# Graph layer and attention layer on 128 small graphs: every engine's work in another fixed order over five slots, with second buffers for probabilities, queries, keys and the halves of x1

### What is the reference?

```python
# first layer, x: (128, 128, 256), adj: (128, 128, 128)
fp = x @ fc_w.T + fc_b
logits = (fp @ q_w.T + q_b) + swapaxes(fp @ k_w.T + k_b, 2, 1)
masked = leaky_relu(logits + (1 - adj) * -1e9)          # slope 0.01
x1 = softmax(masked) @ fp + x
# second layer, 8 heads, DK = 32
q, k, v = x1 @ Wq.T + bq, x1 @ Wk.T + bk, x1 @ Wv.T + bv
a = softmax(q @ k.T / sqrt(DK) + log(clip(adj, 1e-8)))
out = (a @ v) @ Wo.T + bo
y = layer_norm(x1 + out) * gamma + beta
```

### What was edited?

All five engines run `iteration(t)` straight for t = 1 to T + 3, with no loops. A slot now holds the first projection of group t, the aggregation of group t - 1, the projections of queries and keys, the first values and the scores of pair 0 for group t - 2, the remaining attention for group t - 3, and the output projection of pair 1 for group t - 4. The orders on all engines and the order of uses of the two shared banks are new. `probs` has a buffer for each pair; QT, KT and the halves of x1 have one for each parity of the group. The first two groups' `broadcast_k` write score banks. `keep_busy` issues matmuls of the identity whose results nobody reads: 5, 5, 7, 2, 3 and 6 of them ahead of the slots, and 5 and 16 around the last pair's attention. Masking on VectorE beside GpSimd is now done for the last pair alone (for both pairs of the last group before). `scores` waits for four semaphores of drained banks instead of one.

```diff
 BANK_USES = [
-    [("K1", 0), ("Q0", 0), ("V0", 0), ("V1", 0), ("AG1", 1), ("fp1", 2), ("fp3", 2)],
-    [("K0", 0), ("Q1", 0), ("ET", 1), ("AG0", 1), ("fp0", 2), ("fp2", 2), ("kb", 2)],
+    [("K1", 2), ("Q0", 2), ("ET", 1), ("fp0", 0), ("fp2", 0), ("AG1", 1), ("kb", 0)],
+    [("K0", 2), ("Q1", 2), ("AG0", 1), ("fp1", 0), ("fp3", 0), ("V1", 3), ("V0", 2)],
 ]
 LEADING_USES = [
-    [("fp1", 0), ("fp3", 0), ("fp1", 1), ("fp3", 1), ("AG1", 0)],
-    [("fp0", 0), ("fp2", 0), ("kb", 0), ("fp0", 1), ("fp2", 1), ("ET", 0), ("AG0", 0), ("kb", 1)],
+    [("fp0", 0), ("fp2", 0), ("fp0", 1), ("fp2", 1), ("ET", 0), ("AG1", 0)],
+    [("fp1", 0), ("fp3", 0), ("fp1", 1), ("fp3", 1), ("AG0", 0)],
 ]
-WHERE = {name: (b, place, lead) for b, uses in enumerate(BANK_USES) for place, (name, lead) in enumerate(uses)}
+WHERE = {name: (b, place, lag) for b, uses in enumerate(BANK_USES) for place, (name, lag) in enumerate(uses)}
 
...
-        x1T_parts = halves_of("x1T", C, G, N)
+        x1T_parts = [halves_of("x1T0", C, G, N), halves_of("x1T1", C, G, N)]
         residT = [sb("residT0", C, G, N), sb("residT1", C, G, N)]
 
-        QT, KT = sb("QT", C, G, N), sb("KT", C, G, N)
+        QT = [sb("QT0", C, G, N), sb("QT1", C, G, N)]
+        KT = [sb("KT0", C, G, N), sb("KT1", C, G, N)]
         V = sb("V", G, D)
         neg_max = sb("neg_max", R, S * C)
         shifts = sbr("shifts", R, DK)
         shiftsT = sbr("shiftsT", S * C, N)
-        probs = sb("probs", R, S, C, N)
+        probs = [sb("probs0", R, S, C, N), sb("probs1", R, S, C, N)]
         log_sums, rinv = sb("log_sums", C, S, N), sb("rinv", C, S, N)
         OT = sb("OT", C, S, N)
         OT_parts = halves_of("OT", C, S, N)
...
+        def k_bank(u):
+
+            return s_ps[u.n] if u.n < 2 else f_ps[WHERE["kb"][0]]
...
+        SLOTS = range(1, T + 4)
...
+            def keep_busy(count, bank):
+                for _ in range(count):
+                    mm(bank[:, 0:N], ident[:, :], ident[:, :], start=True, stop=True)
...
-                pe.wait_ge(drained["Q1"], k.n + 1)
+                for name in ("K0", "K1", "Q0", "Q1"):
+                    pe.wait_ge(drained[name], k.n + 1)
                 at_least(pe, exp_ready, R * m)
+                if m == 0:
+                    pe.wait_ge(drained["kb"], 2)
...
             def attend(k, p):
 
                 m = nth(k, p)
+                if is_last(k) and p == 1:
+                    pe.wait_ge(drained["V1"], T)
+                    keep_busy(5, f_ps[WHERE["V1"][0]])
                 pe.wait_ge(drained[f"V{p}"], k.n + 1)
-                if is_last(k):
+                if is_last(k) and p == 1:
                     pe.wait_ge(OT_ready, m)
                 else:
                     at_least(pe, scaled_ready, m)
-                if k.known and m == 0:
+                if m == 0:
                     pe.wait_ge(logit_bias_ready, 1)
                     pe.wait_ge(fold_copied, 3)
-                pe.wait_ge(probs_ready, R * (m + 1))
+                if is_last(k) and p == 1:
+                    pe.wait_ge(last_masked, R // 2)
+                    pe.wait_ge(probs_ready, R * m + R // 2)
+                else:
+                    pe.wait_ge(probs_ready, R * (m + 1))
...
                 y_ps = y_bank(k, p)
                 if is_last(k) and p == 0:
-                    pe.wait_ge(drained["V1"], T)
+                    for name, _ in BANK_USES[1 - WHERE["V1"][0]]:
+                        pe.wait_ge(drained[name], T)
                 elif is_last(k):
+                    keep_busy(16, f_ps[WHERE["V1"][0]])
                     pe.wait_ge(OT_ready, PAIRS * T)
-                elif k.known and k.n == T - 2 and p == 1:
-                    pe.wait_ge(drained["Q1"], T)
...
+                if lives(t - 3):
+                    scores(Group(t - 3), 1)
+                if lives(t - 2):
+                    project(Group(t - 2), "K", wk, 1)
+                    project(Group(t - 2), "K", wk, 0)
+                if lives(t - 4):
+                    project_out(Group(t - 4), 1)
+                if lives(t - 2):
+                    project(Group(t - 2), "Q", wq, 0)
+                if lives(t - 3):
+                    transpose_shifts(Group(t - 3), 1)
+                if lives(t - 2):
+                    project(Group(t - 2), "Q", wq, 1)
+                if lives(t - 1, 1):
+                    transpose_atten(Group(t - 1))
+                if lives(t - 3):
+                    shifted_scores(Group(t - 3), 1)
+                    attend(Group(t - 3), 0)
+                if lives(t - 1, 1):
+                    aggregate(Group(t - 1), 0)
+                if lives(t - 2):
+                    scores(Group(t - 2), 0)
+                if lives(t, 2):
+                    project_x(Group(t), 0)
+                    project_x(Group(t), 1)
+                    project_x(Group(t), 2)
+                    project_x(Group(t), 3)
+                if lives(t - 3):
+                    project_out(Group(t - 3), 0)
+                if lives(t - 1, 1):
+                    aggregate(Group(t - 1), 1)
+                if lives(t - 2):
+                    transpose_shifts(Group(t - 2), 0)
+                if lives(t - 3):
+                    values(Group(t - 3), 1)
+                if lives(t, 2):
+                    broadcast_k(Group(t))
+                if lives(t - 2):
+                    shifted_scores(Group(t - 2), 0)
+                if lives(t - 3):
+                    attend(Group(t - 3), 1)
+                if lives(t - 2):
+                    values(Group(t - 2), 0)
...
+            pe.wait_ge(consts_ready, 1)
+            keep_busy(5, s_ps[3])
...
+            keep_busy(5, s_ps[3])
...
+            keep_busy(7, s_ps[3])
+            broadcast_k(Group(1))
+            keep_busy(2, s_ps[3])
+            transpose_atten(Group(0))
+            keep_busy(3, s_ps[3])
+            aggregate(Group(0), 0)
+            aggregate(Group(0), 1)
+            keep_busy(6, s_ps[3])
+            for t in SLOTS:
+                iteration(t)
...
             def upper_x1T(u):
                 act.wait_ge(drained["AG0"], u.n + 1)
                 act.wait_ge(drained["AG1"], u.n + 1)
-                fn(x1T_parts[0][:, :, :, :], x1T[u.parity][:, :, :, :], ACT.Copy).then_inc(x1T_hi_ready, 1)
+                at_least(act, filled["V1"], u.n - 1)
+                fn(x1T_parts[u.parity][0][:, :, :, :], x1T[u.parity][:, :, :, :], ACT.Copy).then_inc(x1T_hi_ready, 1)
 
             def add_out_bias(u, c):
...
+                    exp_scores(Group(t - 3), 1, 0)
+                    exp_scores(Group(t - 3), 1, 1)
+                    exp_scores(Group(t - 3), 1, 2)
+                    exp_scores(Group(t - 3), 1, 3)
+                    log_of_sums(Group(t - 3), 0)
+                    invert_sums(Group(t - 3), 0)
+                    upper_OT(Group(t - 3), 0)
+                if lives(t, 2):
+                    copy_fp(Group(t), 0)
+                    copy_fp(Group(t), 1)
+                    copy_fp(Group(t), 2)
+                    copy_fp(Group(t), 3)
+                if lives(t - 3):
+                    inverse_deviation(Group(t - 3), 0)
+                    copy_v(Group(t - 3), 1)
+                if lives(t - 1, 1):
+                    upper_x1T(Group(t - 1))
+                if lives(t - 2):
+                    exp_scores(Group(t - 2), 0, 0)
+                    exp_scores(Group(t - 2), 0, 1)
+                    exp_scores(Group(t - 2), 0, 2)
+                    exp_scores(Group(t - 2), 0, 3)
+                if lives(t - 3):
+                    log_of_sums(Group(t - 3), 1)
+                    invert_sums(Group(t - 3), 1)
 
...
+                if lives(t - 3):
+                    normalise(Group(t - 3), 0)
+                if lives(t - 2):
+                    row_max(Group(t - 2), 0, 0)
+                    row_max(Group(t - 2), 0, 1)
+                if lives(t - 3):
+                    lower_OT(Group(t - 3), 0)
+                if lives(t - 2):
+                    row_max(Group(t - 2), 0, 2)
+                    row_max(Group(t - 2), 0, 3)
+                    split_shifts(Group(t - 2), 0)
+                if lives(t - 3):
+                    mean_variance(Group(t - 3), 0)
+                if lives(t - 1, 1):
+                    make_x1T(Group(t - 1), 1)
+                if lives(t - 2):
+                    spread_shiftsT(Group(t - 2), 0)
+                if lives(t - 3):
+                    scale_rows(Group(t - 3), 0)
+                if lives(t, 1):
+                    make_logits(Group(t))
+                if lives(t - 2):
+                    clip_adj(Group(t - 2))
+                if lives(t, 1):
+                    max_logits(Group(t))
+                    leaky_relu(Group(t))
+                if lives(t - 3):
+                    normalise(Group(t - 3), 1)
 
             def lower_first(dst, src, hi_ready):
                 dve.wait_ge(hi_ready, 1)
...
             def mask_probs(k, p, r):
 
```

(142 more changed lines are left out.)

291 lines of the change are left out of this document (104 added, 187 removed).

### What does the profiler show before the change?

One profiled execution on the slowest core, in us unless ns is written; L12 is line 12 of the kernel. 1 busy time (PEld: TensorE's weight loads), 2 busy tenths in 40 slices (PEclk: granted clock), 3 DMA queues, 4 the chain that ended last, 5 costly groups with the idle time before them and its releaser, 6 DMA issues.

```text
span 940.4 us, 30849 instructions
## 1 busy us (share of the span) xinstructions
PE 903.6 (96%) x12628; PEld 797.1 (85%) x12628; DVE 701.1 (75%) x1397; ACT 601.4 (64%) x1321; POOL 692.3 (74%) x546
## 2 busy tenths in 40 slices
PE   6799999999999999999999999999999999999884
PEld 5688898888889888889888888988888888888773
DVE  3467877877777787877787787778777778777665
ACT  4466676666666666667666666667666766666552
POOL 1267787777787787778778778778777877877753
PEclk9799999999999999999999999999999999999997
DMA  4011112212201221210221220122121022211001
GB/s 168 23 47 57 47 35 69 68 58 68 67 26 58 69 69 57 69 51 30 69 69 58 68 68 25 57 68 69 58 68 55 27 69 68 64 63 36 28 31 35
DMA packets 33369, 53.86 MB, mean 57 GB/s; under 512 B 2928, under 2 KB 20848, under 8 KB 33264
## 3 DMA queue, kind: packets, MB, share of 16 engines
q1 hardware_dynamic: 33264, 52.19, 17.3%
HBM read 35.40 MB, written 16.78 MB: 55 GB/s over the span
## 4 chain that ended last, share of the span: by engine, by line
PE 94%; DVE 3%; ACT 1%; issue 1%; DMA 0%; POOL 0%; SPq 0%; DVEq 0%; ACTq 0%
PE f_ps L325 40%; PE a_ps L471 9%; PE s_ps L404 7%; PE o_ps L444 7%; PE f_ps L370 6%; PE s_ps L423 6%; PE a_ps L447 6%; PE a_ps L464 3%; PE s_ps L417 3%; PE f_ps L361 2%; PE f_ps L354 2%; PE s_ps L410 1%; DVE neg_max L782 1%; DVE probs L814 1%; ACT probs L610 0%
## 5 line engine op out<-in xcount | busy, mean ns | idle before, releaser
L986 POOL TENSOR_TENSOR probs<-probs,adj_clip 128x512 f32<-128x512 f32 x252 | 338.6, 1376 | 176.3 <-ACT probs L610 176.3
L782 DVE TENSOR_REDUCE neg_max<-s_ps 128x4 f32<-128x512 f32 x256 | 160.7, 681 | 25.1 <-PE s_ps L404 25.1
L610 ACT ACTIVATE probs<-s_ps 128x512 f32<-128x512 f32 x256 | 136.3, 605 | 43.5 <-PE s_ps L423 43.5
L444 PE MATMUL o_ps<-probs,V 128*32 128x128 f32 x2048 | 105.5, 277 | 6.0 <-DVE probs L814 3.1
L447 PE MATMUL a_ps<-probs,ones 128*32 128x128 f32 x2048 | 103.9, 274 | 0.0
L775 DVE SCALAR_TENSOR_TENSOR x1T<-f_ps,cols,xT_in 128x512 f32<-128x512 f32 x64 | 47.7, 745 | 67.9 <-PE f_ps L370 67.9
L591 ACT ACTIVATE OT_hi<-OT 128x512 fp32r<-128x512 f32 x64 | 40.4, 632 | 86.9 <-DVE OT L802 86.9
L1002 POOL TENSOR_TENSOR out_gamma<-scaled,rows 128x512 f32<-128x512 f32 x63 | 82.0, 1301 | 10.5 <-POOL out_sb L1008 3.1
L807 DVE TENSOR_TENSOR OT_lo<-OT,OT_hi 128x512 fp32r<-128x512 f32 x64 | 69.2, 1082 | 23.1 <-ACT OT_hi L591 23.0
L964 POOL TENSOR_TENSOR xT_lo<-xT_in,xT_hi 128x512 fp32r<-128x512 f32 x62 | 78.1, 1281 | 5.9 <-ACT xT_hi L561 5.9
L325 PE MATMUL f_ps<-fcw_hi,xT_hi 128*128 128x258 f32 x256 | 78.5, 307 | 3.7 <-DVE fcw_lo L931 2.0
(11 more groups left out here) (124 smaller groups left out, 2628.5 us busy)
## 6 DMA issues: line engine op xcount, KB each, us to landing
xT_in<-in_xT SPq DMA_DIRECT2D x32, 512.0 KB, 4.6
out<-out_sb SPq DMA_DIRECT2D x63, 256.0 KB, 2.2
adj_in<-in_adj SPq DMA_DIRECT2D x32, 256.0 KB, 3.1
adjT_in<-in_adjT SPq DMA_DIRECT2D x32, 256.0 KB, 2.9
w_in<-in_wT SPq DMA_DIRECT2D x1, 1024.0 KB, 8.7
fcw_nat<-in_fc_w SPq DMA_DIRECT2D x1, 256.0 KB, 3.1
fcw_in<-in_fc_wT SPq DMA_DIRECT2D x1, 256.0 KB, 4.1
rows<-in_row_vectors SPq DMA_DIRECT2D x1, 256.0 KB, 9.1
```

The lines of the kernel that those rows point to most:

```text
L444: mm(o_ps[r * DK:(r + 1) * DK, n], V[:, S * p + s, f0:f0 + DK], probs[:, r, s, o, :], start=True, stop=True)
L610: fn(probs[:, r, :, :, :], s_ps[r][:, :], ACT.Exp).then_inc(exp_ready, 1)
L782: v.tensor_reduce(neg_max[:, r, :], s_ps[r][:, :].rearrange("p (j n) -> p j n", j=S * C), AX_X, ALU.max, negate=True).then_inc(max_ready, 1)
L986: g_.tensor_tensor(probs[:, r, :, :, :], probs[:, r, :, :, :], adj_clip[:, S * p:S * (p + 1), :].unsqueeze(2).to_broadcast([P, S, C, N]), ...
```

### How fast was the old version?

| what | us |
|---|---|
| time, median of 3 | 942.09 (942.01 to 942.11) |
| the profiled execution, its own time | 942.18 |
| its span in the trace | 940.4 |
| TensorE (PE) busy | 903.6 (96%) |
| VectorE (DVE) busy | 701.1 (75%) |
| GpSimd (POOL) busy | 692.3 (74%) |
| ScalarE (ACT) busy | 601.4 (64%) |
| mean granted TensorE clock | 0.985 |

### What happened to the run time?

Run time went down by 1.2%.

The changed kernel takes 930.53 us (median of 4 runs, 929.05 to 931.97), the kernel before 942.10 us: a ratio of 0.988 with a 95% interval of 0.9863 to 0.9897, so 11.6 us faster. The profiled execution took 931.97 us with a span of 930.2 us.

The account below looks back on a forecast made before the run. The prediction took TensorE, busy 279.92 of 280 us, to set the steady pace, with gains only at the ends: 942.1 + 1 - 3 - 2 - 2 = 936 us, with 8 chances in 10 for 927 to 946 us.

Parts of the forecast that it names:

- the steady part can't gain: Steady slots: TensorE busy 279.92 of 280 us with the same matmuls, so 30 full slots unchanged, 1 us lost in stalls.
- the second buffers can't win by themselves: Steady slots: second buffers can only keep TensorE as full as it is; no gain there.
- the start gains 3 us by the clock: Start: identity matmuls keep the clock up, shortening first aggregation by 1.9 us and first projection by 2.7 us; counted 3 us.
- 2 us by filled gaps: Start: TensorE idle 5.8 of 18 us around the first aggregation; the new first slots fill perhaps 2 us.
- the end gains 2 us: End: more matmul work behind the last group's first scores fills waits; 2 us, including 1 us from last output projection's clock.
- The way to the other side: Steady slots: project_x's bank refill after copy_fp and pair 0's project_out stall TensorE 0.4 us each; about 948 us; slower 0.20.
- The sum of -7 at the ends and +1 in the slots: Whole kernel: gains of 3 and 2 us at the start, 2 us at the end, 1 us lost in the slots.

Follow-up runs that it names:

- the kernel with altered ends: Changed kernel without the 28 identity matmuls at the start, the last group's second values ahead of pair 0's output projection on TensorE: 930.44 us, ratio 0.9888.

### Why was the prediction right about the time and wrong about where it came from?

The prediction said 936 us (927 to 946), faster; the kernel took 930.53 us. Direction and range held by luck: the time fell for another reason than the one given.

**That the steady part can't gain, since TensorE is busy for 279.92 of 280 us: wrong, and this was the main term.** The prediction put it at 1 us lost. The slots, one for each group of graphs, went from 27.76 to 27.30 us, 14.8 us over 32 groups, while the busy share stayed at 100%. A busy TensorE was not at its shortest: waits of 0.1 to 0.25 us hide where the matmuls' records overlap (each is 0.27 us or longer, at a distance of 0.12 us in the first projection). The Trainium skill, "Perfetto Trace Analysis", section "Identifying the Most-Contended Engine", says that matmul busy time does not measure how close a kernel is to its limit and points to the arithmetic done against the peak and to the share of weight loads instead; the trace agrees in that between 100 and 800 us the matmuls are busy for 100% in both kernels, while the weight loads rise from 88% to 90% of the time. **The main cause of the 11.6 us is one chain on VectorE that TensorE waited for in each slot.** The shifts are the row maxima that are taken off the scores. In their making a subtraction of 128 x 16 elements took 1.3 us instead of 0.4 us while GpSimd worked (the hold). It delayed TensorE's transpose of the shifts and, through the first layer's logits, the attention output (OT) and the copy of the keys, the first queries. With the old order, old buffers and old loops kept, two edits gave 27.37 us per slot and 929.58 us against 941.39 us (ratio 0.9877, 0.9861 to 0.9894): a wait that put GpSimd's operation behind the subtraction, and q_eff, a small VectorE operation for the logits, moved ahead of the spreading of the shifts. That is 0.39 of the 0.46 us per slot. The wait alone gave 952.08 us, because the hold moved to q_eff; but TensorE's piece that waits for the shifts was 0.25 us shorter with it already, so these 0.25 us are of the hold. How the other 0.14 us divide between the two edits was not separated. In the changed kernel the hold was not put back. There the subtraction ends a microsecond ahead of its transpose, which takes 0.11 us, and the pitch is nearly the same; from this I take it that the new orders win in the steady part because the row maxima end early enough, not because TensorE has less to do.

**The rest of the steady gain, 0.07 us per slot (0.12 us by a run with the same slots and other ends), goes with one change of the array's shape less, and is not settled beyond that.** TensorE changes between full, 32-row and 32-column matmuls 11 times in a slot before and 10 times after. Adding one change to the changed kernel raised the time per slot by 0.10 us, 0.15 us at the place itself, and another order with the same number left it at 27.28 us. The Trainium skill, "TensorEngine Tiling (Array Packing)", section "Key Properties", says that a change of tiling mode drains TensorE; the runs agree, with 0.10 us for the one that was added.

**That the second buffers can't win by themselves: right.** With them alone the kernel took 941.93 us (0.9981 to 1.001 of before), 27.76 us per slot. The new order with single buffers was not run.

**That the start gains 3 us by the clock and 2 us by filled gaps: wrong in sum, open for the clock.** The first aggregation fell from 3.70 to 2.04 us as foreseen, but in the profiled execution the half clock came back at the first keys (4.63 us instead of 3.19 us). Two more kernels, in which only one step of the slot was exchanged, have the same identity matmuls, and their profiles show full clock there. The first projection of group 3 started at 62.65 us in the changed kernel, at 60.34 and 60.04 us in those two, and at 62.33 us in one execution without the 28 identity matmuls. So the identity matmuls may be worth 2 us in some executions and nothing in others. The very first projection, 5.40 us before, took 4.64, 3.66 and 3.25 us with them and 4.63 us without them, so its gain in the changed kernel's profile is not theirs. The 5 us in sum are not seen: the first attention started at 55.8 us before, and at 58.6, 56.3 and 56.0 us with the new start. What the filled gaps gave was not separated from the rest.

**That the end gains 2 us: wrong in sign.** The last output projection did gain 0.9 us (2.30 to 1.43 us). But from the first attention of the last group to the end it took 26.5 us before and 29.1 us after. The attention of the last pair started 14.8 us behind that of the pair ahead of it, 11.75 us before. Between them stood an output projection, as before, and now also the last values, their copy and five identity matmuls (1.38 us); the projection and the values ran at half clock (2.93 and 2.57 us; granted clock 0.51 from 907 to 914 us, 1.00 before). With the values put ahead of the output projection it was 12.6 us, but at full clock, and the half clock alone is worth an estimated 2.4 us by the times of these pieces at either level. So most of the 3.1 us lost goes with the clock, and what the place of the values does is open. Both ends together cost 4.6 us more beside the slots in the profiled executions (52.0 to 56.6 us), 1.7 us more in the fastest one, where the prediction had them win 7 us.

**The way to the other side, TensorE stalled by late copies at the first layer's projection (project_x), did not come.** It takes 3.03 us per slot after and 3.11 us before.

The sum of -7 at the ends and +1 in the slots came out near the measured change only because two terms were wrong in opposite directions: +4.6 and -14.8 us in the profiles. That is luck.

### What carries over to other kernels?

When an engine is busy for the whole span, take the time per slot and compare each piece of the chain with the shortest time that the same piece takes elsewhere. Here a piece that counted 0.33 us in one place and 0.11 us in another was a hidden wait, worth 7 us over 32 slots. Look then for tiny operations of VectorE that take over a microsecond beside GpSimd, and see what they hold up; when you move one out of the way, check which operation takes its place under the hold, since that decides between 952 and 930 us. Matmuls that are meant to keep the clock up must be judged by when the real work ends, and over several executions: the stretch of half clock may move, or be there in one execution and not in the next.

### What did the runs show of the hardware that was not expected?

- A VectorE subtraction of 128 x 16 elements with both inputs in SBUF took 0.18 us with GpSimd waiting, 0.40 to 0.45 us in one place and 1.30 us in another beside GpSimd operations of 1.3 us, and ended with them. q_eff, a tensor_scalar on 128 x 4 elements, took 0.22 us free and 0.91 to 1.11 us beside GpSimd.
- An idle GpSimd for 0.3 us per slot and a reordered 128 x 4 operation were worth as much time as new orders on five engines: 929.58 and 930.53 us.
- With the same 28 identity matmuls at the start the clock was at half for one stretch of 3.4 us in one execution and at full clock from 22 to 40 us in two others; without them it was at half for two such stretches in one execution. The first projection of group 3 started at 62.65, 60.34, 60.04 and 62.33 us.
- At the end of the changed kernel the output projection of 12 matmuls took 2.93 us at half clock, and 1.66 us at full clock in the kernel with altered ends.
